# Attention in units of six heads: scores, softmax, transposes and Gram products split by halves, with the projections between them

**Profiler page.** One profiled execution on the slowest core, in us unless ns is written; L12 is line 12 of the kernel. 1 busy time (PEld: TensorE's weight loads), 2 busy tenths in 40 slices (PEclk: granted clock), 3 DMA queues, 4 the chain that ended last, 5 costly groups with the idle time before them and its releaser, 6 DMA issues.

```text
span 521.8 us, 21324 instructions
## 1 busy us (share of the span) xinstructions
PE 473.0 (91%) x8649; PEld 377.5 (72%) x8649; DVE 338.2 (65%) x884; ACT 270.9 (52%) x1047; POOL 269.8 (52%) x570
## 2 busy tenths in 40 slices
PE   7989999997999879998998979998778999999991
PEld 7867777775776567675776757676566999999991
DVE  4346777777588878789688988987684333333321
ACT  1135555554467666776567756765121544555540
POOL 5222332250468865788368865786023255566632
PEclk9979999999999999999999999999556999999997
DMA  7268000000100000000000011120011133323322
GB/s 256 101 261 351 3 0 0 1 1 1 63 4 4 4 4 5 19 4 21 3 4 19 6 33 36 34 66 19 10 25 39 17 46 46 48 40 45 42 29 23
DMA packets 12829, 22.63 MB, mean 43 GB/s; under 512 B 2400, under 2 KB 9728, under 8 KB 12608
## 3 DMA queue, kind: packets, MB, share of 16 engines
q1 hardware_dynamic: 7696, 16.38, 9.1%
q0 software_dynamic: 4608, 4.72, 6.5%
q10 hardware_dynamic: 432, 0.21, 0.2%
HBM read 17.25 MB, written 4.06 MB: 41 GB/s over the span
## 4 chain that ended last, share of the span: by engine, by line
PE 62%; POOL 17%; DVE 6%; issue 5%; DMA 4%; ACT 4%; SPq 1%; POOLq 0%; DVEq 0%; ACTq 0%
POOL area L590 10%; PE sx L1443 6%; PE sx L1714 6%; PE sx L1532 5%; PE sx L1549 5%; PE sx L1427 4%; PE sx L1539 4%; PE bank L1729 4%; PE duo L1729 4%; PE sx L1718 4%; POOL edge_s L570 3%; DMA out<-area,idx_add 3%; PE sx L1434 3%; POOL dot_turn L572 2%; PE sx L1376 2%
## 5 line engine op out<-in xcount | busy, mean ns | idle before, releaser
L1532 PEld LDWEIGHTS sx<-area 64*64 64x64 f32 x4608 | 87.7, 134 | 27.0 <-issue 6.6
L1532 PE MATMUL sx<-area 64*64 64x65 f32 x4608 | 90.7, 220 | 1.4 <-issue 1.3
L1549 PE MATMUL sx<-spare,outer_l 64*64 64x390 f32 x768 | 87.9, 503 | 0.0
L640 POOL DMA_INDIRECT out<-area,idx_add x24 | 40.6, 1693 | 51.8 <-DVE area L1345 27.4
L590 POOL TENSOR_TENSOR area<-area,eye_stay 128x390 f32<-128x390 f32 x48 | 46.3, 977 | 2.0
L1047 DVE SCALAR_TENSOR_TENSOR area<-area,sx 128x780 f32<-128x780 f32 x48 | 45.8, 955 | 0.3
L572 POOL COPY dot_turn<-dot 128x1 f32<-128x1 f32 x144 | 31.5, 218 | 19.5 <-DVE dot L1066 13.6
L826 ACT ACTIVATE area<-sx,area 128x128 f32<-128x128 f32 x144 | 39.7, 374 | 2.4 <-PE sx L1718 1.8
L1509 PE MATMUL bank<-ident,col 64*64 64x64 f32 x384 | 29.8, 227 | 10.1 <-DVE col L1042 6.6
L1714 PE MATMUL sx<-area 128*128 128x128 f32 x288 | 37.5, 282 | 1.6 <-issue 0.8
L816 ACT COPY area<-duo 128x128 f32<-128x128 f32 x24 | 6.4, 265 | 61.6 <-PE duo L1706 61.6
(11 more groups left out here) (312 smaller groups left out, 1124.9 us busy)
## 6 DMA issues: line engine op xcount, KB each, us to landing
w2a<-w SPq DMA_DIRECT2D x1, 4608.0 KB, 14.2
area<-xp SPq DMA_DIRECT2D x8, 384.0 KB, 8.7
big<-w SPq DMA_DIRECT2D x1, 3072.0 KB, 22.1
big<-w SPq DMA_DIRECT2D x16, 96.0 KB, 2.5
front<-b SPq DMA_DIRECT2D x1, 768.0 KB, 3.7
x_rows<-front SPq DMA_DIRECT2D x16, 48.0 KB, 2.0
out<-hid SPq DMA_DIRECT2D x16, 48.0 KB, 2.3
tokw<-tok_w SPq DMA_DIRECT2D x1, 576.0 KB, 5.7
```

Of the source, the lines that this page charges most:

```text
L640: pool.indirect_dma_start(out=out, out_offset=bass.IndirectOffsetOnAxis(ap=idx_add[:, j:j + 1], axis=0), in_=yout[j % 2], in_offset=None, ...
L1532: pe.matmul(P[k][halves[t], u, h, :], src[halves[u], t, h, 0:NPATCH], src[halves[u], t, h, :], start=(h == 0), stop=False)
L1549: last = pe.matmul(P[k][halves[t], u].rearrange("p h n -> p (h n)"), outer_l[k][halves[u], t, :], outer_r[k][halves[u]].rearrange("p h n - ...
```

**Old kernel.**

| what | value |
|---|---|
| time, median of 3 runs | 523.27 us (521.45 to 526.28) |
| profiled execution, its own time | 523.58 us |
| its span | 521.8 us |
| PE busy over the span | 473.0 us (91%) |
| DVE, ACT, POOL busy | 338.2, 270.9, 269.8 us |
| first scores of pair 0, of pair 1, of pair 5, of pair 6 | 24.92, 43.33, 91.87, 104.00 us |
| 91.20 to 102.70 us (11.50 us): busy PE, DVE, ACT, POOL | 11.50, 8.20, 6.12, 2.97 us |
| last exponential of pair 7 ends; last Gram products start, end | 127.92; 129.80, 133.20 us |
| first matmul of the iterations | 138.39 us |

**Task.**

```python
q, k, v = (qkv[0] * scale, qkv[1], qkv[2])
q_m = landmark_pool(q, num_landmarks)
k_m = landmark_pool(k, num_landmarks)
S_A = q @ jnp.swapaxes(k_m, -1, -2)
S_C = q_m @ jnp.swapaxes(k, -1, -2)
S_B = q_m @ jnp.swapaxes(k_m, -1, -2)
maxC = S_C.max(axis=-1, keepdims=True)
expA = jnp.exp(S_A - S_A.max(axis=-1, keepdims=True))
expC = jnp.exp(S_C - maxC)
expB = jnp.exp(jnp.maximum(S_B - maxC, -88.0))
v_aug = jnp.concatenate([v, jnp.ones_like(v[..., :1])], axis=-1)
pinv = moore_penrose_iter_pinv(expB, pinv_iters)
prod = expA @ (pinv @ (expC @ v_aug))
ctx = prod[..., :-1] / jnp.maximum(prod[..., -1:], 1e-08)
```

**Patch.** Each chain of twelve heads is cut into two units of six, the upper heads first (`u` 0), with semaphores counted by unit. DVE runs maximum, maximum, subtraction, subtraction, clamp, clamp over the two units. On ACT, the exponential, the copy of the transposes and the copies of the Gram products are done by halves, in a new order in which Gram copies stand between the exponentials of two units. The transposes on PE are of six heads, with the K, V, Q and V projections of the next pair between and behind them. Between the scores of an image and its own transposes PE now has only the Gram products of the image before; before the change it had the other image's transposes, the Q/K block and the Gram products there for image 0, and Gram products, a V projection, the transposes of x and the next scores for image 1. The Gram products of one image alternate between two column tiles of TensorE (output partitions 0 to 63 and 64 to 127), in one PSUM bank instead of two. The loops over pairs on PE, ACT and DVE are written out. In the diff, `...` stands for removed lines, which the kernel above shows.

```diff
--- before.py
+++ after.py
@@ -258,7 +258,7 @@
                                                for b in (2, 3)]
         half_heads = [sx[m][0:N, :, 0:HH * N].rearrange("p b (h n) -> p b h n", n=N) for m in range(2)]
         halves = [slice(NPATCH * u, NPATCH * (u + 1)) for u in range(2)]
-        gram = [sx[m][halves[m], :, 0:HH * XW].rearrange("p b (h n) -> p b h n", n=XW) for m in range(2)]
+        gram = [sx[m][:, 0, 0:HH * XW].rearrange("p (h n) -> p h n", n=XW) for m in range(2)]
         gcls = [bank[2 + m][halves[m], 256:256 + HH * (VA + 1)].rearrange("p (h v) -> p h v", h=HH) for m in range(2)]
         HP = sx
         XP, YP = bank[0], bank[1:3]
@@ -370,6 +370,10 @@
             return 25 * g + 1 + 3 * ((n + 1) // 2) + n // 2
+        def unit(i, m, u):
+            return 4 * i + 2 * m + u
         def settled(eng):
             eng.wait_ge(w_in, 16)
@@ -665,69 +669,83 @@
             def transposed_x(i):
                 act.wait_ge(xnT_done, i + 1)
...
+                if i:
                     act.wait_ge(v_done, 2 * i)
                 for k, (dst, rows) in enumerate(((xT_h, DA), (xT_l, DA))):
                     act.copy(dst[:, :, 0:NPATCH],
                              bank[0][0:rows, 128 * k:128 * k + 128].rearrange("p (m n) -> p m n", m=2),
                              ).then_inc(xT_ok, 1)
...
+            def k_out(i):
+                s = i % 2
+                act.wait_ge(qk_done, 2 * i + 1)
+                if i > 1:
+                    act.wait_ge(score_done, unit(i - 1, 0, 0))
                     act.wait_ge(kbd_ok, 2 * i - 2)
...
                 for f, src in ((0, bank[1][0:CH, 260:390]), (1, bank[0][0:CH, 256:386])):
                     act.activation(kT[s][:, f].rearrange("p m n -> p (m n)"), src,
                                    ACT.Identity, bias=qkb[:, 2 + f:3 + f], scale=1.0).then_inc(k_ok, 1)
...
+            def q_out(i):
+                act.wait_ge(qk_done, 2 * i + 2)
+                for f in range(2):
+                    act.activation(qT[i % 2][0:CH, f].rearrange("p m n -> p (m n)"),
+                                   bank[1][0:CH, 130 * f:130 * f + 130],
+                                   ACT.Identity, bias=qbs[:, f:f + 1], scale=DH ** -0.5).then_inc(q_ok, 1)
+            def exponential(i, m, u):
+                heads = slice(HH * (1 - u), HH * (2 - u))
+                act.wait_ge(clamp_ok, unit(i, m, u) + 1)
+                act.activation(xexp[m][:, heads, :], sdiff[m][:, heads, :], ACT.Exp).then_inc(exp_ok, 1)
+            def transpose_out(i, m, u):
+                act.wait_ge(xt_done, unit(i, m, u) + 1)
+                if i and u == 0:
+                    act.wait_ge(csum_ok, 2 * (i - 1) + m + 1)
+                act.copy(xtv[m][0:N, HH * (1 - u):HH * (2 - u), 0:N], half_heads[m][:, 1 - u]).then_inc(xtv_ok, 1)
+            def gram_out(i, m, t):
+                heads = slice(HH * t, HH * t + HH)
+                if t == 0:
+                    act.wait_ge(gram_done, 2 * i + m + 1)
+                act.copy(gall[halves[m], i, heads], gram[m][halves[t], :, 0:N]).then_inc(g_ok, 1)
+                act.copy(wall[halves[m], i, heads], gram[m][halves[t], :, N:XW]).then_inc(w_ok, 1)
+            def attention(i):
+                exponential(i, 0, 0)
+                if i:
+                    gram_out(i - 1, 1, 0)
+                transpose_out(i, 0, 0)
+                exponential(i, 0, 1)
+                if i:
+                    gram_out(i - 1, 1, 1)
+                transpose_out(i, 0, 1)
+                if i < PAIRS - 1:
+                    k_out(i + 1)
+                exponential(i, 1, 0)
+                gram_out(i, 0, 0)
+                transpose_out(i, 1, 0)
+                exponential(i, 1, 1)
+                if i < PAIRS - 1:
+                    q_out(i + 1)
+                gram_out(i, 0, 1)
+                transpose_out(i, 1, 1)
+                if i < PAIRS - 2:
+                    transposed_x(i + 2)
             transposed_x(0)
...
+            k_out(0)
+            q_out(0)
+            transposed_x(1)
             deviation1(2, slice(FIRST, PAIRS))
             act.wait_ge(rows_zero, 4)
             act.wait_ge(zero_ok, 2)
...
+            for i in range(PAIRS):
+                attention(i)
+            for t in range(2):
+                gram_out(PAIRS - 1, 1, t)
             def edge_out(g, n, k):
@@ -898,24 +916,30 @@
                                   rstd[:, bass.ds(i, 1)], ALU.subtract, ALU.mult).then_inc(xn_ok, 1)
...
+            def maxima(i, m):
+                for u in range(2):
+                    dve.wait_ge(score_done, unit(i, m, u) + 1)
+                    dve.tensor_reduce(rmax[:, m, HH * (1 - u):HH * (2 - u)], half_heads[m][:, 1 - u],
+                                      AX.X, ALU.max).then_inc(rmax_ok, 1)
+                for u in range(2):
+                    heads = slice(HH * (1 - u), HH * (2 - u))
+                    dve.wait_ge(rmax_ok, unit(i, m, u) + 1)
+                    dve.tensor_tensor(sdiff[m][:, heads, :], half_heads[m][:, 1 - u],
+                                      rmax[:, m, heads].unsqueeze(2).broadcast_to([N, HH, N]),
+                                      ALU.subtract).then_inc(diff_ok, 1)
+                for u in range(2):
+                    heads = slice(HH * (1 - u), HH * (2 - u))
+                    dve.wait_ge(diff_ok, unit(i, m, u) + 1)
+                    dve.tensor_scalar(sdiff[m][:, heads, :], sdiff[m][:, heads, :], -88.0, None,
+                                      ALU.max).then_inc(clamp_ok, 1)
             normalise(0)
             normalise(1)
             for t in range(FIRST, PAIRS - 2):
                 embedded(t)
...
+            maxima(0, 0)
             for t in range(PAIRS - 2, PAIRS):
                 embedded(t)
             add_eps(2, TILES, slice(FIRST, PAIRS))
@@ -943,9 +967,8 @@
                     vb[0:N, :].rearrange("p (h d) -> p h d", h=H), ALU.add).then_inc(vx_ok, 1)
             def column_sums(i, m):
...
+                dve.wait_ge(xtv_ok, unit(i, m, 1) + 1)
+                dve.tensor_reduce(csum[:, (2 * i + m) * H:(2 * i + m + 1) * H], xtv[m][0:N, :, 0:N],
                                   AX.X, ALU.add).then_inc(csum_ok, 1)
             def last_rows(i, m):
@@ -958,19 +981,19 @@
                 dve.tensor_reduce(gdw[halves[m], bass.ds(i, 1), :].rearrange("p a v -> p (a v)"),
                                   gdw_t[halves[m]].rearrange("p h v -> p v h"), AX.X, ALU.add).then_inc(gcls_ok, 1)
...
+            def attention(i):
+                if i:
+                    maxima(i, 0)
+                    column_sums(i - 1, 1)
                 values(i, 0)
...
+                if i:
                     last_rows(i - 1, 1)
                 values(i, 1)
...
+                maxima(i, 1)
+                if i < PAIRS - 2:
                     normalise(i + 2)
...
                 column_sums(i, 0)
+                last_rows(i, 0)
             dve.wait_ge(zero_ok, 2)
             dve.wait_ge(masks_ok, 3)
@@ -978,21 +1001,16 @@
                 dve.tensor_reduce(tile_of[:, t:t + 1],
                                   ident[:, :].rearrange("p (u t n) -> p t u n", u=2, t=2)[:, t], AX.XY,
                                   ALU.add).then_inc(masks_ok, 1)
...
+            for i in range(PAIRS):
+                attention(i)
             column_sums(PAIRS - 1, 1)
             last_rows(PAIRS - 1, 1)
...
             dve.wait_ge(csum_ok, B)
             dve.tensor_reduce(mx3[0:N, 0:1], csum[:, :], AX.X, ALU.max).then_inc(gmax_ok, 1)
             dve.wait_ge(gcls_ok, B)
             dve.tensor_reduce(mx3[:, 2:3], gdw[:, :, VA], AX.X, ALU.max).then_inc(gmax_ok, 1)
...
+            dve.wait_ge(w_ok, 2 * B)
             dve.tensor_reduce(mx3[:, 1:2], wall[:, :, :, VA - 1], AX.XY, ALU.max).then_inc(gmax_ok, 1)
             dve.wait_ge(gmaxT_done, 1)
             dve.tensor_reduce(grow[0:1, 0:1], bank[2][0:1, 0:128], AX.X, ALU.max).then_inc(scale_step, 1)
@@ -1005,7 +1023,7 @@
             dve.wait_ge(gbc_done, 1)
             dve.tensor_copy(cscale[:, :], bank[2][:, 384:385]).then_inc(cscale_ok, 1)
             dve.wait_ge(cscale_ok, 1)
...
+            dve.wait_ge(g_ok, 2 * B)
             def begin(g, k):
@@ -1395,17 +1413,26 @@
                 pe.transpose(bank[0][0:DA, 0:128], xn[:, 0:DA], ident[:, :])
                 pe.transpose(bank[0][0:DA, 128:256], xn[:, DA:D], ident[:, :]).then_inc(xnT_done, 1)
...
+            def project(i, fs):
                 xh, xl = (x[:, :, :].rearrange("p m n -> p (m n)") for x in (xT_h, xT_l))
...
+                for f in fs:
                     dst = bank[1][0:CH, 130 * f:130 * f + 130] if f < 3 else bank[0][0:CH, 256:386]
                     last = two(dst, wqkv_h[:, CH * f:CH * f + CH], wqkv_l[:, CH * f:CH * f + CH], xh, xl)
                 last.then_inc(qk_done, 1)
+            def project_k(i):
+                pe.wait_ge(xT_ok, 2 * i + 2)
+                if i:
+                    pe.wait_ge(q_ok, 2 * i)
```

(112 more changed lines are left out.)

18 lines of the change are left out of this document (removed).

**Predicted.** TensorE was the limit before; after the change it would wait for the softmax chain, 14.4 us a pair instead of 12.1. Six periods cost about 14 us, first pair 1, last some 3 back: about +12, 534.5 us, range 523 to 547.

**After the run.** Slower: a run takes 6.4% more time than it did.

The change makes the kernel slower: 556.36 us (553.6 to 557.79, four runs) against 523.52 us, a ratio of 1.064 (95% interval 1.060 to 1.069). All of it arises before the iterations of the pseudo-inverse: their first matmul begins at 172.87 us and not at 138.39 us, 34.5 us later, and what follows takes 383 us in both traces.

A forecast was written before the change was run, and what follows sets the result against it.

The forecast's parts named there:

- the direction: Whole kernel: slower than before, chance 0.77, against 0.13 for faster and 0.10 for within 1%.
- the wait: Attention stage, TensorE between an image's scores and its transposes: 2.5 us of work against a 4.1 us chain, idle about 1.5 us.
- the sum: Time ahead of the iterations: six longer periods about 14 us, first pair 1, last pair some 3 back; about +12 us.
- The Gram blocks fall from 1.92 to about 1 us: TensorE, two Gram blocks a pair: 1.92 us to about 1 us each if the column tiles overlap.
- A pair takes 14.4 us: Attention stage: with halves ending at 7.0 and 7.5 us, a pair takes about 14.4 us instead of 12.1.
- The fixed costs added at every half: VectorE and ScalarE: half of the 0.97 us operation 0.56, of the 0.56 us clamp 0.36, exponential 0.50, copies 0.47 us.
- the second exponential ended: ScalarE: after Gram copies (0.7) and the transposed copy (0.5), the second exponential ends near 5.8 us from the scores' start.
- Idle TensorE may lower the granted clock: TensorE: a risk on the slow side that idling lowers its clock; no size given.
- The first pair was to cost 1 us: First pair of the attention stage: costs 1 us more.
- The last pair was to give back 3 us: Last pair of the attention stage: short, with faster final products, gives back some 3 us.

**Why the prediction was wrong: the direction and the wait held, the clock and a busy GpSimd were left out of the sum.**

The forecast was 534.5 us with a range to 547; measured were 556.36 us. Its steps, with one that it did not have:

1. The Gram blocks fall from 1.92 to about 1 us in two column tiles. They fell to 1.08 us. Right.
2. TensorE will wait about 1.5 us for the softmax chain, as the transposes now follow their own scores closely, so the saved time is idle time. Right. In the trace of the change the first transposes begin 3.9 us or more after the start of their scores, and TensorE waits 0.4 to 2.0 us for the exponential (5.0 us in pair 6); with GpSimd kept away from the clamps it waits 1.1 us. With every Gram block done twice the kernel did not get slower but 13.4 us faster (542.9 us), so TensorE's own work is off the path there.
3. A pair takes 14.4 us. With full clock and undisturbed clamps (Gram products twice and GpSimd's spread of K held back) it took 13.31 us. The fixed costs added at every half were sized a little too high: two subtractions of six heads were taken as 2 x 0.56 us and took 1.02 us back to back, and the second exponential ended 5.5 us behind the start of the scores, not 5.8. This error made the forecast too slow, not too fast.
4. Idle TensorE may lower the granted clock. This stood as a risk and not in the sum, where it counted nothing, and it is the step that failed. After a wait of 2.01 us at 91.4 to 93.4 us the granted clock fell to 0.5, the 1.2 GHz level, and scores took 2.81 and not 1.48 us. From 45 to 130 us the mean granted clock was 0.83 in place of 1.00. Scores and transposes lie on the chain in this order, so the half clock lengthens the path directly. With Gram products doubled as filler, all clamps as in the change, the clock was 1.00 and the pair period 13.90 us in place of 16.23: 2.3 us a pair, 13.4 us in the time. The rule of the Trainium skill (TensorE: Matmul & The Clock Gate, What's actually happening) is that a gate lets pass half or all of the clock's pulses by how busy the array has been lately. Both runs agree with it: 0.83 with waits of up to 2.0 us, 1.00 with waits of 0.3 to 1.2 us.
5. Not foreseen at all: the clamps of image 1 now coincide with operations of GpSimd. They took 1.15 to 1.50 us in place of 0.62 in pairs 1 to 5, beside the spread of K, and 4.92 us in pair 6, where GpSimd adds the bias to all tokens right behind the spread: 7.6 us more in all, 4.3 of them in pair 6. With the spread held back until the clamps were done, and nothing else changed, they took 0.62 us and the kernel 537.3 us, 19 us less, as the shorter waits also brought the clock back to 0.96. With the clock at 1.00 either way, because the Gram products were done twice, the same edit gave 8.0 us. In the kernel before, the same spread ran beside short operations of VectorE of 0.27 to 0.42 us, which took no longer there; its clamp met the bias addition in pair 6 (1.84 us and not 0.56), and TensorE then waited 0.16 us. The Trainium skill (SBUF — State Buffer, SBUF: two separate sides) has VectorE and GpSimd share a pair of ports as an exclusive lock: an operation of VectorE in a two-port mode and one of GpSimd exclude each other, and the one that starts first holds it for its whole length. The traces agree: the clamps that began at 91.58 us ended at 93.08 us, with GpSimd busy until 92.25 us; and with the projections moved into the wait, where the clamps started 0.16 us before the end of GpSimd's first operation, they took 0.65 us and GpSimd's second one 1.99 us and not 1.50.

Two smaller terms were mis-sized as well. The first pair was to cost 1 us: pair 1 started 5.2 us later. The last pair was to give back 3 us: in the change it took 1.1 us more, and with full clock and free clamps it gave back 1.1 us. By the traces the iterations began 34.5 us later, and this is the sum: 5.2 us ahead of pair 1, 20.5 us in the five periods to pair 6, 7.7 us in pair 6 and 1.1 us in pair 7.

Clock and collision are not separate costs. Taking away the first gave 13.4 us, the second 19.0 us, both together 21.4 us (534.9 us). That what remained, 11.4 us above the kernel before, is close to the 12 us of the forecast's sum is luck: the iterations began 10.9 us later there, 5.0 us from the late start of pair 1, 5.9 us from five periods of 13.31 us, and nothing from the last two pairs, where the forecast had 1 us, six times 2.3 us and 3 us back.

The main cause of the measured outcome is the order on TensorE and ScalarE, not the column tiles and not the units' extra instructions: with the K and Q projections moved into TensorE's wait and the second exponential directly behind the first, all else as in the change, the kernel took 530.2 us, 26 us less, at 11.45 us a pair, below the 12.13 us of the kernel before. That order opened the wait, and the wait brought the half clock and, with its timing, the collision. The order also costs by itself: 11.45 us a pair stand against 13.31 us where clock and clamps were out of the way. The column tiles alone in the kernel before gave 520.7 us (0.992): a small gain, not the 13 us that TensorE's saved work (16 blocks of 0.84 us) would suggest, because ScalarE's copies of the Gram results then held up the next scores by 0.25 to 0.63 us.

What stays open: which of the two, the projections or the second exponential, gives more of the 26 us; why the first scores of pair 0 come 2.5 us later in the changed kernel (27.46 against 24.92 us), of which only 0.7 us is a wait between the K and Q projections of pair 0; and how much of the loss in the last two pairs is their low clock.

**What to carry to other kernels.**

When a change takes work from the busiest engine, look at what stands between a result and its first use in the new order: work that hid a latency is worth more there than behind the use. On TensorE price the wait twice, once as idle time and once as the half clock on what follows in the chain: here waits of up to 2 us cost another 13.4 us that way. And when a chain moves in time, look at which GpSimd operations it will now run beside: two clamps of 0.62 us together took 1.5 us beside a spread of 3 us, and 4.9 us where a bias addition of 3.4 us followed it.

**What the runs showed of the hardware.**

- Adding work made the kernel faster: 192 more Gram products (384 matmuls in the records) took 13.4 us off, with the granted clock from 45 to 130 us at 1.00 in place of 0.83.
- From 45 to 130 us, with waits of 0.3 to 1.2 us, long and short in turn, ahead of the first transposes of an image the granted clock stayed at 1.00 (Gram products twice); with waits of 1.1 us it was 0.96 (the spread of K held back), with waits of 0.4 to 2.0 us 0.83 (the change).
- Alternate column tiles took 1.08 us for 24 recorded matmuls of 82 columns against 1.92 us in one column tile, a factor of 1.8.
- Two half-size operations of VectorE that do not depend on each other cost little more than one whole: 1.02 against 0.97 us for the subtraction, 0.62 against 0.56 us for the clamp.
- Two clamps of VectorE that began during the second operation of GpSimd's spread ended 0.5 to 0.8 us after it (pairs 1 to 5 of the change). Begun 0.16 us before the end of the first operation, with the projections moved into the wait, they took 0.65 us, and the second GpSimd operation 1.99 us and not 1.50.
